# An attention and mixture-of-experts layer on one Trainium2 core: scatters in pairs, and the order of the weights made elsewhere

**Profile.** One profiled execution on the slowest core, in us unless ns is written; L12 is line 12 of the kernel. 1 busy time (PEld: TensorE's weight loads), 2 busy tenths in 40 slices (PEclk: granted clock), 3 DMA queues, 4 the chain that ended last, 5 costly groups with the idle time before them and its releaser, 6 DMA issues.

```text
span 887.5 us, 13643 instructions
## 1 busy us (share of the span) xinstructions
PE 559.2 (63%) x4004; PEld 433.6 (49%) x4004; DVE 534.1 (60%) x1425; ACT 421.9 (48%) x869; POOL 367.0 (41%) x416
## 2 busy tenths in 40 slices
PE   0275748667878887877410876687878786994000
PEld 0153435445545554554200866677777676884000
DVE  3643637656667567665786755555555555663588
ACT  5043637554656555555200756655655555674000
POOL 7411212644444334334564254455545454566000
PEclk9997979886888778787755899989879988898555
DMA  5998988995655546541224475555566555751786
GB/s 116 251 233 192 261 205 222 261 273 132 141 142 142 129 128 136 143 170 66 75 95 127 153 238 192 188 186 188 186 198 200 192 184 189 223 171 69 290 328 234
DMA packets 68881, 160.88 MB, mean 181 GB/s; under 512 B 12441, under 2 KB 32943, under 8 KB 66784
## 3 DMA queue, kind: packets, MB, share of 16 engines
q1 hardware_dynamic: 47024, 98.75, 38.7%
q0 software_dynamic: 19632, 59.43, 22.4%
q10 hardware_dynamic: 2176, 2.10, 0.7%
HBM read 90.34 MB, written 74.07 MB: 185 GB/s over the span
## 4 chain that ended last, share of the span: by engine, by line
PE 37%; DVE 15%; ACT 12%; issue 10%; DMA 9%; another core or an unknown queue 8%; SPq 6%; POOL 2%; ACTq 0%; DVEq 0%; POOLq 0%
PE SC L1405 9%; PE ST L1253 7%; PE OX L1270 6%; PE ST L1417 5%; DVE OT L1022 3%; DMA ACC<-y_rows 3%; SPq L429 3%; ACT PE_T L1180 3%; DVE MX L731 3%; ACT PE_T L1086 3%; PE SC L1235 3%; DVE PICK L818 3%; PE OX L1417 2%; DMA KP<-k_scr 2%
## 5 line engine op out<-in xcount | busy, mean ns | idle before, releaser
L731 DVE TENSOR_REDUCE MX<-SC 128x4 f32<-128x1024 f32 x128 | 154.6, 1216 | 133.3 <-PE SC L1235 96.1
L1086 ACT ACTIVATE PE_T<-ST 128x512 f32<-128x512 f32 x256 | 140.6, 597 | 184.1 <-PE ST L1253 134.3
L671 POOL DMA_INDIRECT y_rows<-PE_T,IDXE x128 | 127.0, 992 | 164.7 <-ACT PE_T L1180 114.3
L627 POOL DMA_INDIRECT x_rows<-XN,IDX x128 | 125.0, 977 | 75.8 <-DVE IDX L788 41.2
L1253 PE MATMUL ST<-QC,KP 128*128 128x256 f32 x512 | 123.9, 363 | 32.5 <-issue 15.9
L1405 PE MATMUL SC<-XTP,WP 128*128 128x320 f32 x768 | 135.7, 330 | 0.0
L1253 PEld LDWEIGHTS ST<-QC,KP 128*128 128x128 f32 x512 | 87.3, 227 | 82.5 <-issue 38.6
L1405 PEld LDWEIGHTS SC<-XTP,WP 128*128 128x128 f32 x768 | 126.7, 209 | 0.1
L1235 PE MATMUL SC<-KP,QC 32*128 32x256 f32 x512 | 61.9, 350 | 99.1 <-issue 36.8
L1235 PEld LDWEIGHTS SC<-KP,QC 32*128 32x128 f32 x512 | 42.1, 215 | 114.8 <-issue 82.9
L957 DVE TENSOR_TENSOR PE_T<-SC,PE_T 128x320 f32<-128x320 f32 x64 | 31.5, 492 | 110.8 <-ACT PE_T L1162 94.1
(11 more groups left out here) (135 smaller groups left out, 800.2 us busy)
## 6 DMA issues: line engine op xcount, KB each, us to landing
W<-experts_dram SPq DMA_DIRECT2D x64, 384.0 KB
x_rows<-FILL POOLq DMA_DIRECT2D x40, 576.0 KB, 10.4
XE<-x_rows SPq DMA_DIRECT2D x64, 288.0 KB
ACC<-y_rows SPq DMA_DIRECT2D x16, 1024.0 KB, 7.2
QC<-q_scr SPq DMA_DIRECT2D x64, 128.0 KB
X<-x_rows SPq DMA_DIRECT2D x32, 144.0 KB
k_scr<-KS SPq DMA_DIRECT2D x16, 256.0 KB
q_scr<-QS SPq DMA_DIRECT2D x16, 256.0 KB, 5.0
```

Of the source, the lines that this page charges most:

```text
L627: pool.indirect_dma_start(x_rows, bass.IndirectOffsetOnAxis(ap=IDX[:, rows, k:k + 1], axis=0), XN2[:, rows, :], None).then_inc(dispatched[ ...
L671: pool.indirect_dma_start(y_rows, bass.IndirectOffsetOnAxis(ap=IDXE[:, n % YS, j:j + 1], axis=0), Y[:, n % YS, j, :], None, bounds_check=T ...
L731: nc.vector.tensor_reduce(MX[:, u // 4].rearrange("p r (j g) -> p j r g", j=2)[:, :, :, group(u) % 4], SC[:, u % 2, :, :].rearrange("p j ( ...
L1086: nc.scalar.activation(PE_T[:, h % EXP_RING, :], ST[:, j, :], ACT.Exp, scale=SCALE).then_inc(exp_done, 1)
```

**Old kernel.**

| | us |
|---|---|
| median of 3 runs | 881.79 (879.36 to 907.23) |
| the profiled execution | 889.3 |
| its span, first to last instruction | 887.5 |
| mean granted clock of PE over the span | 0.812 of full speed |

**Task.**

```python
def xattn(q, k, v):                       # 8 heads of 8 rows for each of 32
    qk = einsum('bdm,bdn->bmn', qh, kh) / sqrt(8)      # 256 x 256 per head
    return einsum('bmn,bcn->bcm', softmax(qk), vh)
x = x + tanh(g_xattn) * xattn(layernorm(x), ctx, ctx)
h = layernorm(x)                          # 2048 rows of 256
probs = softmax(h @ router.T)             # 64 experts, the 8 largest count
for e in range(64):
    acc += comb[:, e] * (silu(h @ gate_e.T) * (h @ up_e.T)) @ down_e.T
x = x + tanh(g_ffn) * acc
```

**Modification.** Three things are moved; no arithmetic is different.

1. `dispatch`: scatters 2, 4 and 6 of a tile wait for the second scores of units 3, 5 and 7 of the running turn, as long as the turn has second scores.
2. `send`: the second scatter of a step also waits for the high part of the rows four experts on, the third for the high part of the weights four experts on. POOL's loop is cut to six rounds, and the last eight steps are written out.
3. `order_weights` goes. Of the 128 picks 32 (FIRST_PICKS) are made after the table, 96 in DVE's loop over the experts, two a step: one behind `hidden`, one behind `low_hidden`. The multiplication of W8 by the gate goes behind the experts.

```diff
@@ dispatch (POOL)
                     for k in range(a, b):
-
+                        if k in (2, 4, 6) and T.has(-1):
+                            need(pool, st_done, T.count(-1, HPT, 4 + 2 * k))
                         pool.indirect_dma_start(x_rows, ...
@@ send (POOL)
                 for j in range(2):
                     hold(pool, POOL_H, y_weighted, e * NJ + (j + 1))
+                    if j and more(i, n + 4):
+                        hold(pool, POOL_H, xt_high, e + 5)
                     pool.indirect_dma_start(
...
                 if n % 2:
                     hold(pool, POOL_H, y_weighted, e * NJ + NJ)
+                    if more(i, n + 4):
+                        hold(pool, POOL_H, w_high, e + 5)
...
-            with pool.Fori(1, E // SLOTS) as i:
+            with pool.Fori(1, E // SLOTS - 1) as i:
                 for n in range(SLOTS):
                     send(i, n)
+            for n in range(SLOTS):
+                send(E // SLOTS - 1, n)
@@ (DVE)
-            def order_weights(t):
-
-                need(dve, kept, t + 1)
-                need(dve, route, 8 * t + 7)
-                for k in range(K8):
-                    n = t * K8 + k
-                    need(dve, picked, n)
-                    nc.vector.scalar_tensor_tensor(out=PICK[:, :], in0=GOES[:, t], scalar=ROWS8[:, n:n + 1], in1=PRM[:, t],
-                                                   op0=ALU.is_equal, op1=ALU.mult, accum_out=W8[:, n:n + 1]).then_inc(picked, 1)
+            FIRST_PICKS = 2 * (TILES * K8 // 2 - (E - 2 * SLOTS))
+
+            def order_weight(t, at):
+
+                if not (isinstance(at, int) and at == 0):
+                    need(dve, picked, at)
+                nc.vector.scalar_tensor_tensor(
+                    out=PICK[:, :], in0=GOES[:, bass.ds(t, 1), :].rearrange("p a e -> p (a e)"),
+                    scalar=ROWS8[:, bass.ds(at, 1)], in1=PRM[:, bass.ds(t, 1), :].rearrange("p a e -> p (a e)"),
+                    op0=ALU.is_equal, op1=ALU.mult, accum_out=W8[:, bass.ds(at, 1)]).then_inc(picked, 1)
@@ turn (DVE)
-                if T.b in (TILES, TILES + 1, TILES + 2, TILES + 3):
-                    for t in range(3 * (T.b - TILES), 3 * (T.b - TILES) + 3):
-                        order_weights(t)
@@ after the table (DVE)
-            for t in range(12, TILES):
-                order_weights(t)
-            dve.wait_ge(picked, TILES * K8)
-            nc.vector.tensor_scalar(W8[:, :], W8[:, :], TG[:, 1:2], None, ALU.mult).then_inc(gated, 1)
-            dve.wait_ge(gated, 1)
+            for at in range(FIRST_PICKS):
+                if at % K8 == 0:
+                    dve.wait_ge(kept, at // K8 + 1)
+                    dve.wait_ge(route, 8 * (at // K8) + 7)
+                order_weight(at // K8, at)
@@ expert_step (DVE)
+            def pick(i, n, a):
+
+                if not isinstance(i, int):
+                    order_weight(i * 2 + (FIRST_PICKS - 2 * SLOTS) // K8 + n // 4, i * (2 * SLOTS) + FIRST_PICKS - 2 * SLOTS + n * 2 + a)
+
             def expert_step(i, n):
                 hidden(i, n)
+                pick(i, n, 0)
                 if more(i, n + 2):
                     low_rows(i, n + 2)
                 low_hidden(i, n)
+                pick(i, n, 1)
                 if more(i, n + 2):
                     low_weights(i, n + 2)
                 indices(i, n)
```

More of the change, by code:

```diff
@@ L994, in _ @@
                 expert_step(0, n)
+            dve.wait_ge(kept, TILES)
+            dve.wait_ge(route, 8 * TILES)
             with dve.Fori(1, E // SLOTS - 1) as i:
@@ L1011, in _ @@
                     nc.vector.tensor_copy(Y[:, 0, 0, :], YP[0]).then_inc(o_weighted, 1)
+            dve.wait_ge(picked, TILES * K8)
+            nc.vector.tensor_scalar(W8[:, :], W8[:, :], TG[:, 1:2], None, ALU.mult).then_inc(gated, 1)
+            dve.wait_ge(gated, 1)
             for t in range(0, TILES, 2):
```

**After the run.** The kernel now needs 6.3% less time.

| | before | changed |
|---|---|---|
| median of the runs, us | 885.49 (879.36 to 907.23, 4 runs) | 828.32 (824.67 to 831.39, 4 runs) |
| ratio | | 0.937, 95% interval 0.929 to 0.946 |
| profiled execution, us (span) | 889.3 (887.5) | 829.8 (828.0) |
| mean granted clock | 0.812 | 0.853 |

What follows compares the result with a forecast made beforehand. PE's finished signals reach ACT and DVE late during POOL's long runs of indirect scatters. Attention 30, experts 42, picks -5 and drain 2 sum to 69 us: 881.8 to 813 us, upper end 862, with B held down to 748.

Steps and rivals of the forecast that it cites:

- Rival C: Whole kernel: the scatters aren't the holder, signals are late for another reason, only the drain is left; 880 us, chance 0.05.
- until shortly after its last: Scatter runs: PE's signals reach ACT and DVE late from about the third scatter; a run of eight holds 7.3 us.
- 30 us forecast: Attention, scatters cut by waits: 3.0 us saved a turn over ten turns, bounds 10 and 48 us.
- The 0.7: Attention: share of the loss that goes, as runs of eight hold 7.3 us and runs of four 2.2.
- 42 us forecast for the waits in send: Experts: 23 pairs of steps go from 10.66 to 8.84 us each; bounds 0 and 82 us.
- A run of five is thus cut into pieces of one or two, with the gate between them: Experts: the waits for ACT's copies, queued behind the gate, split POOL's five scatters; basis of the 42 us.
- rival A: Whole kernel: waits are met already, attention saves 15 us, experts nothing; 865 us, chance 0.10.
- 8.84 us a pair: Experts: pace of the profiled stretch from 754.01, with scatter pieces of two and three, taken as the new pace.
- 5 us forecast: Experts: cost of 96 picks moved into DVE's loop, bounds 0 and 32 us.
- 2 us forecast: Drain: 2.2 of the 2.47 us that the last tile's scatters waited for an index of DVE goes.
- B: Whole kernel: pieces of two hold nothing, experts reach POOL's 7.1 us a pair, attention gains 4.8 a turn; 750 us, chance 0.12.
- D: Whole kernel: any scatter holds PE's signals, the pair at the turn's end costs 28 us; 908 us, chance 0.05.

Runs made afterwards that it cites:

- stand-ins: Kernel before, six of a tile's eight attention scatters replaced by POOL clearing a tile of its own: seven turns took 127.5 us, 18.2 each.
- p1: Kernel before with only the waits in dispatch added: 843.4 us against 882.9, ratio 0.963.
- e1: Changed kernel with send's waits asking for PE's gate and up of three steps on instead of ACT's copies: 820.1 us.
- n1: Changed kernel with the loop's 96 picks left out: 827.3 us, experts 308.0 against 309.6.
- c12: Kernel before with the waits in dispatch and send, the weights' order as before: 836.8 us against 884.9, ratio 0.949.
- p3: Kernel before with only the weights' order changed (picks among the experts): 894.7 us against 882.9, ratio 1.025.
- d1: Changed kernel with dispatch's waits one unit later (scatters 2, 4, 6 behind units 5, 6, 7): 840.3 us.
- b1: e1 with dispatch's scatters 2 and 4 behind units 5 and 7, scatter 6 behind unit 0 of the next turn: 837.7 us.
- b2: e1 with a pause (POOL clearing 128 x 640 numbers) instead of a wait ahead of dispatch's scatters 2, 4, 6: 811.3 us.

**Why the prediction was right, and where its terms were off.**

**What bounds the kernel: right, and shown.** The reading of the earlier trace rows holds in its cause: take the scatters and leave POOL busy, and the waits are gone; pause between pairs, and they are gone. Rival C (the scatters aren't the holder) falls with the stand-ins. The prediction had weighed a rule against itself, of the Trainium skill, SBUF — State Buffer, section Who interferes with whom: DMA never contends with a compute engine. The traces agree as to the matmuls: unit 5's second scores last 0.74 us beside the scatters and 0.73 us beside the stand-ins. But the rule was no ground to leave the scatters out: what waits for PE starts late while POOL issues them.

**How long a signal is held: wrong.** The prediction has it held "until shortly after its last" scatter, and took the 0.11 us between the run's end and DVE's start as evidence. That was chance: over the eight turns DVE's long waits end between 2.1 us ahead of the run's end and 1.5 us behind it, and the longest of ACT's waits in each turn ends ahead of it. Only behind the run of four is the start close to the end in every turn.

**Attention: 30 us forecast, 29.6 measured** up to the last first score, and in p1 the drain got 4.6 us shorter as well, where turn 16, still with second scores, lies. So the term is worth some 32 to 34. The picture was right: the run is 4, 2, 2, "remote" fell to 21.8 us (20 forecast), a turn to 19.7 (20). That the size came so close is in part luck. The 0.7 was worked out from a run of eight that holds to its end, 7.3 us against 2.2, which the trace does not bear out; ACT's "remote" fell by 0.47 and DVE's by 0.94, and only their sum by 0.67. And the clock, which rose, was not in the sum.

**Experts: 42 us forecast for the waits in send, about 22 measured in the whole stage, picks included,** of which p1 shows 15 without any waits in send. The step that failed is "A run of five is thus cut into pieces of one or two, with the gate between them". The waits are for ACT's copies, and ACT runs two steps in one go (gates at 560.45 and 563.65, 3.2 us apart) once the held signal comes. By the time POOL gets to them, what they ask for is there, 0.3 to 0.5 us apart. So the run of five stays; this is rival A, held there to be one for the whole kernel, but only true among the experts. What the waits do is to start the run sooner: POOL's idle ahead of it is 2.84 us where the earlier trace rows has 4.29. The row that was chosen for the price, 8.84 us a pair, belonged to another pattern; 9.42 was measured. The wait on the very signal that is held (e1) got 9.17.

**Picks: 5 us forecast, 0 to 2 measured** (n1; c12 beside the changed kernel). DVE's busy time in the loop is 148.64 us with them and 134.41 in n1, 14 us more and not the 32 of the bound. This holds beside the waits in send; what they cost without these isn't shown.

**Drain: 2 us forecast, 3.4 to 5.2 measured** (78.4 to 75.0 for p3; 74.4 to 69.2 from c12 to the changed kernel). The prediction counted only the last tile's wait of the earlier trace rows.

**Rivals.** B (full relief, 750) did not come: four scatters still delay PE's signals, and among the experts five. D (slower) was wrong for this change, but its place was right: scatters at the turn's end cost d1 and b1 12 to 16 us in attention and drain, by a run of four in the one, and in the other by POOL's own queue, whose next instruction DVE waits for. The prediction had looked at that queue and named SP's writes, not DVE's `bias`.

**What to carry to other kernels.**

Where an engine idles on another that has long been done, look at what a third engine is issuing just then: here the idle lay within POOL's run of scatters or ended about 1 us behind it, in turn after turn. That is a clue and no proof; the proof was to take the scatters away and keep POOL busy. A wait cuts a run only if what it asks for comes late enough: to ask for the very signal that is held up (e1) cut about half of the experts' runs, a pause of its own (b2) all of those in attention, a copy that follows from the signal hardly any. And before work is moved on a queue, list what stands behind it there and who waits for each of these: 2.5 us of scatters were harmless until a 0.57 us operation of which DVE was in need stood behind them.

**What the runs showed of the hardware.**

- While POOL issues a run of indirect scatters (0.96 to 1.0 us each in attention, 0.30 apart), signals of finished PE matmuls come late, from the third scatter on. In runs of eight unit 5's came 3.40 us late in turn 9, ahead of the run's end, and the next ones 1.38 and 1.44 us after it. Behind a run of four ACT started 0.89 to 1.07 us after its end in eight turns, behind the run of five among the experts shown above 0.67 us. With a pause of 0.82 us behind every second scatter, 0.2 us of "remote" was left. POOL's own wait for PE is late in the same way (252.60, 1.31 us of "remote"). By which way the scatters delay the signals isn't shown.
- POOL busy for 6.32 us with clearing memory delays nothing.
- The same 48 steps took 250.4 and 234.9 us in two profiles of one code, and the kernel before 860 to 909 us over all its runs; with the waits for ACT's copies in send they took 225 to 228 in six profiles, and the version with pauses stayed within 810.5 to 812.2 in its four runs. Why the pace varies without these waits was not traced.
